# Turning probability blocks of an attention kernel on the full array instead of in 64-row halves

**Profile.** The page is one execution under the profiler, slowest core; times in us unless marked ns, Lnnn a source line. Parts: engine busy times, 40 slices in busy tenths (PEclk is TensorE's granted clock), DMA queues, the critical chain, the costliest instruction groups (busy, mean ns, idle before and its releaser), DMA issues.

```text
span 106.8 us, 2733 instructions; the slowest of 8 cores (106.1 to 106.8 us)
## 1 busy us (share of the span) xinstructions
PE 100.6 (94%) x998; PEld 73.5 (69%) x998; DVE 75.9 (71%) x284; ACT 70.0 (66%) x205; POOL 48.2 (45%) x91
## 2 busy tenths in 40 slices
PE   4999979999999989999998999999999999999990
PEld 1358746542858867885886788588687687876890
DVE  0386575496797789679778977977995788268651
ACT  5116914679869459776946986696696688582630
POOL 6326025639909543920864193077049045622000
DMA  2889930000000000000000000000000000000002
GB/s 49 196 280 203 275 152 0 0 3 0 9 0 3 6 0 0 0 6 0 0 6 0 3 0 0 6 0 0 6 0 0 3 6 0 0 6 0 0 0 98
DMA packets 2317, 3.52 MB, mean 33 GB/s; under 512 B 384, under 2 KB 1408, under 8 KB 2304
## 3 DMA queue, kind: packets, MB, share of 16 engines
q1 hardware_dynamic: 2304, 3.34, 11.2%
HBM read 3.08 MB, written 0.26 MB: 31 GB/s over the span
## 4 chain that ended last, share of the span: by engine, by line
PE 80%; DVE 9%; POOL 6%; issue 1%; ACT 1%; DVEq 0%; ACTq 0%; POOLq 0%
PE bank L805 17%; PE bank L748 16%; PE bank L764 8%; PE bank L822 6%; PE bank L638 5%; PE bank L651 5%; PE bank L627 5%; PE bank L691 4%; POOL prob L283 4%; PE bank L629 3%; PE bank L628 3%; DVE pt L537 2%; DVE bank L526 2%; PE bank L633 2%; PE bank L726 2%; PE bank L723 2%
## 5 line engine op out<-in xcount | busy, mean ns | idle before, releaser
L283 POOL TENSOR_SCALAR prob<-prob,rrec 128x128 f32<-128x128 f32 (+2 forms) x64 | 32.9, 536 | 31.2 <-DVE rrec L532 31.2
L353 ACT ACTIVATE prob<-bank,negm 128x128 f32<-128x128 f32 (+2 forms) x64 | 32.9, 532 | 8.8 <-DVE negm L526 8.8
L526 DVE CUSTOM_DVE_ANT_0 bank<-bank,mask 128x128 f32<-128x128 f32 (+2 forms) x64 | 29.6, 516 | 2.5 <-PE bank L748 2.4
L748 PE MATMUL bank<-k,q 64*128 64x128 f32 (+3 forms) x128 | 20.0, 445 | 0.8 <-DVE pt L537 0.8
L805 PEld LDWEIGHTS bank<-pt,v 128*64 128x64 f32 x288 | 16.2, 137 | 5.3 <-issue 3.8
L805 PE MATMUL bank<-pt,v 128*64 128x128 f32 (+1 forms) x288 | 19.4, 288 | 0.1
L537 DVE COPY pt<-bank 128x384 f32<-128x384 f32 (+1 forms) x24 | 13.4, 600 | 5.3 <-PE bank L764 5.1
L748 PEld LDWEIGHTS bank<-k,q 64*128 64x128 f32 x128 | 10.9, 186 | 5.1 <-issue 4.5
L764 PEld LDWEIGHTS bank<-ident,prob 64*128 64x128 f32 x320 | 11.1, 139 | 4.0 <-issue 2.7
L353 ACT ACTIVATION_READ_ACCUMULATOR prob<-bank,negm 128x1 f32 x64 | 13.5, 210 | 0.0
L764 PE MATMUL bank<-ident,prob 64*128 64x64 f32 x320 | 12.7, 226 | 0.1
(11 more groups left out here) (72 smaller groups left out, 127.6 us busy)
## 6 DMA issues: line engine op xcount, KB each, us to landing
wqk<-w_qk SPq DMA_DIRECT2D x4, 256.0 KB, 7.1
wffn_i<-w_ffn SPq DMA_DIRECT2D x3, 192.0 KB, 5.0
wv<-w_v SPq DMA_DIRECT2D x2, 256.0 KB, 7.1
wo<-w_o SPq DMA_DIRECT2D x1, 512.0 KB, 8.7
xres<-x SPq DMA_DIRECT2D x2, 128.0 KB, 3.1
out<-xres SPq DMA_DIRECT2D x2, 128.0 KB, 1.7
bout<-b_out SPq DMA_DIRECT2D x1, 128.0 KB, 8.1
vec<-vectors SPq DMA_DIRECT2D x1, 1.0 KB, 5.7
```

The lines of the kernel that those rows point to most:

```text
L283: last = pool.tensor_scalar(cols, cols, stat(rrec, s, i, h), 1.0, ALU.mult, ALU.mult)
L353: last = act.activation(prob[h][:, s % SLOTS, cols], b_s[s % SLOTS][h][:, cols], ACT.Exp, bias=stat(negm, s, i, h), scale=-1.0, accum_out= ...
L526: last = dve.tensor_tensor_reduce(tile, tile, mask[:, SEQ - P * (q + 1):], scale=-1.0, scalar=-MASKED, op0=ALU.add, op1=ALU.min, accum_out ...
L748: last = pe.matmul(b_s[s % SLOTS][h][:, block_cols(s, i)], q_sb[n % 2][half(h), q * P:(q + 1) * P], k_sb[n % 2][half(h), 0:(q + 1) * P], s ...
```

**Starting point.**

- time, median of 3 runs: 108.62 us (108.59 to 108.75)
- profiled execution: span of the slowest core: 106.8 us (cores 106.1 to 106.8)
- TensorE matmuls busy: 100.6 us, 94%, 998 instructions
- TensorE weight loads busy: 73.5 us, 69%
- VectorE / ScalarE / GpSimd busy: 75.9 / 70.0 / 48.2 us
- half transposes (line 764): 320
- copies of turned blocks: VectorE 24, 13.4 us; ScalarE 24, 11.7 us
- granted TensorE clock: 0.998 to 1.000 of full speed on every core

**Task.**

```python
# x: (8, 512, 128); 16 heads of 64; the feed-forward part has 384 hidden units
x = x + 0.5 * ffn(layernorm(x))
x = x + attn(layernorm(x))
x = x + 0.5 * ffn(layernorm(x))

# attn, for each sequence:
q, k, v = split(einsum('bnd,ed->bne', layernorm(x)*gamma+beta, w_qkv))   # per head: 512 x 64
sim  = (q * 64**-0.5) @ k.T                     # 512 x 512, causal
attn = softmax(where(causal, -max, sim))        # minus the row maximum
out  = attn @ v                                 # needs attn with its keys on the partitions
return out @ w_out.T + b_out
```

**Patch.** Each head's blocks are turned by one transpose of 128 rows each, into the bank of that head. The semaphore `probsT_done` now counts heads, not steps; ScalarE copies the bank of head 0 once that head is done, VectorE the bank of head 1. The tile `pt` has the same content and layout as before. The wait of the transposes for the exponentials of both heads is dropped; the wait for each head's normalised probabilities stays.

```diff
             def copy_probs(s):                      # ScalarE
-                blocks = 2 * cols_of(s) // P
-                act.wait_ge(probsT_done, s + 1)
-                act.activation(pt[:, s % SLOTS, 0:blocks, 0:DH],
-                               b_s[s % SLOTS][0][:, 0:blocks * DH].rearrange("p (b q) -> p b q", q=DH), ACT.Copy).then_inc(pt_ready[0], 1)
+                blocks = cols_of(s) // P
+                act.wait_ge(probsT_done, 2 * s + 1)
+                act.activation(pt[:, s % SLOTS, 0:blocks, :].rearrange("p b q -> p (b q)"),
+                               b_s[s % SLOTS][0][:, 0:blocks * P], ACT.Copy).then_inc(pt_ready[0], 1)
...
             def copy_probs(s):                      # VectorE
-                blocks = 2 * cols_of(s) // P
-                dve.wait_ge(probsT_done, s + 1)
-                dve.tensor_copy(pt[:, s % SLOTS, 0:blocks, DH:],
-                                b_s[s % SLOTS][1][:, 0:blocks * DH].rearrange("p (b q) -> p b q", q=DH)).then_inc(pt_ready[1], 1)
+                blocks = cols_of(s) // P
+                dve.wait_ge(probsT_done, 2 * s + 2)
+                dve.tensor_copy(pt[:, s % SLOTS, blocks:2 * blocks, :].rearrange("p b q -> p (b q)"),
+                                b_s[s % SLOTS][1][:, 0:blocks * P]).then_inc(pt_ready[1], 1)
...
             def transpose_probs(s):                 # TensorE
                 blocks = cols_of(s) // P
-                pe.wait_ge(exps_ready, 2 * s + 2)
                 if s % 3 == 0 and 0 < s <= 3 * VROUNDS:
                     pe.wait_ge(values_copied, s // 3)
                 for h in range(2):
                     pe.wait_ge(probs_ready, 2 * s + h + 1)
                     for b in range(blocks):
-                        for part in range(2):
-                            rows, at = half(part), (h * blocks + b) * DH
-                            last = pe.transpose(b_s[s % SLOTS][part][:, at:at + DH], prob[h][rows, s % SLOTS, b * P:(b + 1) * P],
-                                                ident[rows, rows])
-                last.then_inc(probsT_done, 1)
+                        last = pe.transpose(b_s[s % SLOTS][h][:, b * P:(b + 1) * P], prob[h][:, s % SLOTS, b * P:(b + 1) * P], ident[:, :])
+                    last.then_inc(probsT_done, 1)
```

**Estimate beforehand.** The prediction took TensorE to bound the kernel from the first transposes of probabilities to the last pair. Its terms, 5 x 0.82 + 2 x 0.43 + 0.12 = 5.1 us over the kernel before, gave 113.7 us, range 112.4 to 114.9.

**Outcome.** The edit cost 4.2% of the run time.

The changed kernel takes 113.14 us (median of 4 runs, 113.10 to 113.48) against 108.63 us before; the ratio is 1.0418, with a 95% interval of 1.0402 to 1.0434. It is 4.5 us slower. The profiled execution has a span of 111.4 us on its slowest core (110.7 to 111.4), 4.6 us more than before, at a granted clock of 0.999 to 1.000.

A forecast was written before the change was run, and what follows sets the result against it.

The forecast's parts named there:

- TensorE bounds the kernel in the attention part: From the first transposes of probabilities to the last pair, TensorE was taken to set the kernel's time.
- A block costs 70 ns because its halves stream beside each other: Old transposes: 40 halves in 1.40 us, 35 ns each, a rate explained only by two 64-row halves running beside each other.
- The strongest rival: Transposes: 70 ns pays for weight loads and issue, so a full transpose costs 70 ns too; about 107.9 us, faster given 0.05.
- A full transpose costs 0.111 us: New transposes, priced from full-array fp32 matmuls: 20 take 2.22 us a pair in place of 1.40, 0.82 us more.
- Five of the pairs 1 to 7 pay all, and two fill a gap of 0.39 us: Pairs 1 to 7: five pay 0.82 us each; two, where TensorE waited for VectorE copies, pay 0.43 each.
- The last pair pays 0.82 us like the others: Last pair's transposes: counted among the five pairs with everything on the chain, 0.82 us more.
- The first pair pays 0.12 us: First pair: transposes hide behind GpSimd's 4.11 us of dividing; only three blocks follow it, adding 0.12 us.
- The copies keep their size: Copies after the transposes: claimed to keep their size, with no term in the sum.
- ScalarE's start one head earlier is off the chain: ScalarE's copy may begin one head earlier, but was claimed to be off the chain, with no term in the sum.

**Why the kernel became slower, and where the prediction was off.**

The main cause: before, a 128x128 block was turned as two halves of 64 rows that ran beside each other in the array, and a block cost 70 ns (40 halves of a pair in 1.40 us). One transpose on all 128 rows has the array to itself and costs 109 ns (20 in 2.18 us), 0.78 us more per pair of heads, on an engine that was already the one that sets the time. With both halves forced to the same 64 rows and nothing else changed (the lower half of a block was never turned), a half cost 66 ns in place of 35 and the kernel took 116.1 us instead of 108.8, so the halves' price did rest on their running together. The trace of the kernel before shows it too: its transposes start in twos, 3 ns apart and then some 60 ns to the next two, while those of the changed kernel start 109 ns apart.

The prediction was 113.7 us (112.4 to 114.9); measured were 113.14 us, against 108.63 before. Point by point, with the eight pairs of heads counted from 0 to 7:

- *TensorE bounds the kernel in the attention part, so longer transposes show at the end.* Right. In the changed kernel's chain all 20 transposes of each of the first seven pairs stand in full, and the kernel is 4.20 us late after them.
- *A block costs 70 ns because its halves stream beside each other.* Right, though argued only from a ratio of rates. The first test seemed to deny it: with each head's upper halves ahead of its lower ones the kernel took 108.8 us, not the 113 expected. With longer runs on the same rows it took 110.2 us, with the same rows throughout 116.1. A half can run beside one that stands several instructions further on, so order is a weak test of running together, and taking the partner away is a strong one. The Trainium skill, "TensorE: Matmul & The Clock Gate", section "Measured speedup vs the span model", puts a pack of tiles at the time of one matmul and some 4 ns for each further tile. The traces agree: two halves of the kernel before start 3 ns apart, and 66 ns for a half alone stand against 70 ns for two together.
- *The strongest rival, that the 70 ns of a block pay for weight loads and issue and half as many instructions would be quicker.* It failed: with 160 instructions fewer a pair took 0.78 us longer.
- *A full transpose costs 0.111 us, read from full-array fp32 matmuls of the same size, so a pair pays 0.82 us.* Nearly right: 109 ns and 0.78 us. That is 0.04 us a pair too much.
- *Five of the pairs 1 to 7 pay all, and two fill a gap of 0.39 us where TensorE had waited for copies.* Right for the two: the transposes filled the gap and the copies left the chain. Pairs 1 and 3 added 0.49 and 0.41 us where 0.43 was forecast for each; 0.39 of each came from transposes and copies, the other 0.10 and 0.02 from the scores ahead of them, which the forecast left out. Pairs 2, 4, 5 and 6 added 0.71, 0.70, 0.80 and 0.79 where 0.82 was forecast. In pairs 2 and 4 the scores gave 0.07 back: behind a gap they had taken 2.43 us, now they take 2.36.
- *The last pair pays 0.82 us like the others.* This is the term that was mis-sized. It added 0.32 us up to the statistics of the next layer norm. Its transposes did take 0.82 us more (1.02 + 0.66 + 0.88 = 2.56 against 0.49 + 0.52 + 0.33 + 0.40 = 1.74 us), but in this pair full-array work stands between the transposes. After halves it was slow: the residual's two matmuls took 0.63 us and four output matmuls 0.64, against 0.43 and 0.45 after full transposes, 0.39 us given back. And at its end the chain had 0.68 us of output matmuls before (0.66 and a 0.02 gap) and has 0.58 of a VectorE copy with a like gap after, 0.10 less. 0.82 - 0.39 - 0.10 = 0.33. With full transposes in the last pair alone the kernel took 108.97 us against 108.66, 0.31 more (0.17 to 0.40). The Trainium skill, "TensorEngine Tiling (Array Packing)", section "Key Properties", says that a change of tiling mode drains the engine. The 0.2 us at each of these two boundaries agree. The full transposes themselves pay on the way out of half-array work: 8 of them took 1.02 us and the last 6 took 0.88, where 8 and 6 at 109 ns are 0.87 and 0.65.
- *The first pair pays 0.12 us, as the rest hides behind GpSimd.* Too small: 0.30. Counted were only the three blocks after GpSimd's last product. But TensorE gets to this pair's transposes late, at 26.7 us in both kernels, behind the projections and values. From there 40 halves at 35 ns need until 28.1, when GpSimd's last product (28.17) was the later one; 20 full ones need until 28.92, past GpSimd, and all of them stand in the chain.
- *The copies keep their size, and ScalarE's start one head earlier is off the chain.* Right for the copies: 602 and 534 ns against 600 and 532. Right for the start in pairs 0 to 6. In the last pair it was wrong: full transposes with both copies waiting for the whole step, as before the change, took 113.3 us against 113.1, and that kernel's chain is 0.28 us longer there, because TensorE waits for the last probabilities. The 0.32 us that the last pair paid hold with the early start; without it they would be about 0.60, by this difference.

The sum of the terms, from the chains: the first pair 0.30, pairs 1 and 3 0.90, pairs 2, 4, 5 and 6 3.00, the last pair 0.32, the rest -0.08 (from 4.53 to 4.45): 4.4 us, against a forecast of 5.1 and a measured 4.5. The last pair was forecast 0.50 us too high, and pairs 2, 4, 5 and 6 together 0.28. The first pair was forecast 0.18 too low, which by luck brought the sum nearer.

**What to carry to other kernels.**

Half as many instructions is no gain where the halves used different rows of the array: read the price from the chain, as time for a group divided by its count, and not from the record of one instruction, which was 223 ns both at 35 and at 66 ns of distance. The distances between the starts of records show as well which instructions run side by side. Where work on part of the array meets full-array work, count the boundaries too; going over to the full array wherever its neighbours already use it costs less than the rate alone says.

**What the runs showed of the hardware.**

- Two 64-row transposes of fp32 blocks on different rows cost 70 ns together, two on the same rows 132 ns (2 x 66), one of 128 rows and 128 columns 109 ns. The 70 ns are 1.40 us by 20 blocks; inside a row of transposes two start every 63 ns, and the rest of the 70 lies at its two ends.
- TensorE overlaps them across several instructions, and starts matmuls on other rows out of the order of the program (a score product 0.06 us ahead of the last transpose, where all transposes were on the same 64 rows). The times: alternating rows 1.40 us for 40, runs of 3 and 4 on the same rows 1.45, of 6 and 8 1.70, no change of rows 2.6.
- The first full-array work after half-array work took about 0.2 us longer than the same work after full-array work (0.63 against 0.43 us for two matmuls of 256 columns, 0.64 against 0.45 for four of 128), with no idle time of TensorE in the records. The way back cost about 0.1 us: in the changed kernel the first score product on 64 rows started 203 ns after the last full transpose, where the transposes start 109 ns apart.
